# Row loads one body ahead, ScalarE for half of the weight copies, and lots of three and five batches

**Trace summary.** The page is one execution under the profiler, slowest core; times in us unless marked ns, Lnnn a source line. Parts: engine busy times, 40 slices in busy tenths (PEclk is TensorE's granted clock), DMA queues, the critical chain, the costliest instruction groups (busy, mean ns, idle before and its releaser), DMA issues. The chain is left out here.

```text
span 1007.5 us, 18830 instructions
## 1 busy us (share of the span) xinstructions
PE 814.3 (81%) x5585; PEld 608.3 (60%) x5585; DVE 654.5 (65%) x1525; ACT 479.2 (48%) x1001; POOL 421.3 (42%) x520
## 2 busy tenths in 40 slices
PE   2798716787626979999999999996458899999993
PEld 2566606787513545565656566545335799999862
DVE  4478644666756987777787777745731455568556
ACT  3375412222211556767676676773122365655520
POOL 3563667517337503233324332221067730174174
PEclk9899857999867999999999999995569899999997
DMA  5920014434314313213121312100012222233222
GB/s 161 363 68 1 32 47 136 120 104 135 95 68 135 102 30 97 72 54 101 39 94 35 105 63 64 32 1 0 0 43 74 71 87 72 78 107 96 80 58 73
DMA packets 82154, 80.44 MB, mean 80 GB/s; under 512 B 9856, under 2 KB 61758, under 8 KB 82110
## 3 DMA queue, kind: packets, MB, share of 16 engines
q1 hardware_dynamic: 73122, 62.68, 20.4%
q0 software_dynamic: 8192, 16.79, 5.6%
q10 hardware_dynamic: 796, 0.42, 0.2%
HBM read 41.06 MB, written 38.80 MB: 79 GB/s over the span
## 5 line engine op out<-in xcount | busy, mean ns | idle before, releaser
L1595 ACT ACTIVATE Pb<-ps,low 128x512 f32<-128x512 f32 x320 | 216.6, 689 | 133.2 <-PE ps L1694 87.6
L902 POOL DMA_INDIRECT YG<-yslots,slot x128 | 133.3, 1042 | 158.3 <-DMA yslots<-yb 88.2
L1473 DVE TENSOR_REDUCE m<-ps 128x4 f32<-128x1024 f32 x128 | 156.3, 1222 | 54.7 <-PE ps L1671 36.5
L1694 PE MATMUL ps<-Q,KZ 128*128 128x128 f32 (+3 forms) x512 | 172.2, 398 | 4.8 <-ACT Pb L1595 3.9
L390 POOL DMA_INDIRECT xslots<-XN,slot x128 | 125.4, 980 | 72.2 <-issue 37.6
L1397 POOL TENSOR_SCALAR_AFFINE_SELECT Pb<-Pb 128x512 f32<-128x512 f32 (+1 forms) x84 | 67.8, 807 | 190.6 <-ACT Pb L1595 190.0
L1239 PE MATMUL ps<-xT,wst 128*128 128x128 f32 x960 | 140.2, 285 | 5.9 <-DVE wst L1109 3.3
L1694 PEld LDWEIGHTS ps<-Q,KZ 128*128 128x128 f32 x512 | 93.0, 192 | 81.8 <-ACT Pb L1595 56.1
L1251 PE MATMUL ps<-wst,hb 128*128 128x128 f32 x960 | 137.1, 281 | 0.0
L1239 PEld LDWEIGHTS ps<-xT,wst 128*128 128x128 f32 x960 | 126.4, 201 | 7.3 <-DVE wst L1109 4.0
L1068 ACT ACTIVATE hb<-ps,upb 128x128 f32<-128x128 f32 x320 | 91.5, 369 | 76.9 <-PE ps L1239 76.9
(11 more groups left out here) (256 smaller groups left out, 1248.5 us busy)
## 6 DMA issues: line engine op xcount, KB each, us to landing
xt<-xslots SPq DMA_DIRECT2D x40, 256.0 KB
yslots<-yb SPq DMA_DIRECT2D x40, 256.0 KB, 2.4
terms<-high SPq DMA_DIRECT2D x32, 256.0 KB, 2.2
Q<-terms SPq DMA_DIRECT2D x128, 48.0 KB
KZ<-terms SPq DMA_DIRECT2D x128, 48.0 KB
xslots<-YG SPq DMA_DIRECT2D x2, 2560.0 KB, 11.7
terms<-low SPq DMA_DIRECT2D x16, 256.0 KB, 2.3
X<-in_L_attn_x_dram SPq DMA_DIRECT2D x4, 512.0 KB, 5.9
```

Of the source, the lines that this page charges most:

```text
L902: pool.indirect_dma_start(out=s.YG[:, TB * w + j, k, :], out_offset=None, in_=s.yslots[group][:, :], in_offset=bass.IndirectOffsetOnAxis(a ...
L1473: w = dve.tensor_reduce(top[:, :, (TB + 1, 3, TB, None, 1)[u]], ps.rearrange("p (t g k) -> p g t k", t=2, g=HG), AX.XY, ALU.max)
L1595: act.activation(Pb[:, NCH * (gg % 2) + c, :], bank(4 + c % 2), ACT.Exp, bias=s.low[:, :], scale=DH ** -0.5)\
L1694: w = pe.matmul(ps[:, col:col + T - kt * P], KZ[:, HG * gg + g, kt * P:kt * P + P], Q2[gg % 2][:, kt * P:T], start=True, stop=not masked)
```

**Starting point.**

| | us |
|---|---|
| time, median of 3 runs | 1008.38 (1006.87 to 1008.65) |
| profiled execution, its own time | 1009.49 |
| span of the profile | 1007.5 |
| PE busy | 814.3 (81%) |
| DVE busy | 654.5 (65%) |
| ACT busy | 479.2 (48%) |
| POOL busy | 421.3 (42%) |

**Computes.**

```python
x = x + lru_layer(layernorm(x))
x = x + ffn0(layernorm(x))
x = x + attention(layernorm(x))
x = x + ffn1(layernorm(x))

def ffn0(x):                     # tokens x: (4096, 128), E = 8, K = 2
    topv, topi = top_k(x @ router_w.T, 2)
    w = softmax(topv)
    for e in range(8):
        out += gate[:, e] * (gelu(x @ w1[e].T) @ w2[e].T)        # 128 -> 256 -> 128

def ffn1(x):
    top_scores, top_idx = top_k(sigmoid(x @ gate_w + bias), 2)   # then scaled to sum 1
    combined = sum over e of w[:, e] * 0.1 * (gelu(x @ up_w[e] + up_b[e]) @ down_w[e] + down_b[e])  # 128 -> 512 -> 128
    shared = (gelu(x @ sw_up + sb_up) @ sw_down + sb_down) * 0.1
    out = shared + combined
    return out / (max(abs(out)) + 1e-6)
```

**Patch.**

`GROUPS` goes from (4, 4) to (3, 5): lot 0 has four bodies and lot 1 six, instead of five and five. Lot 0 is routed one turn earlier in the recurrence stage (`RANK = GROUPS[0] + 2`), all its 12 tiles are scattered there (`FRONT_TILES`), and `GD = GROUPS[0]`, the number of shared batches ahead of the second layer's experts, becomes three. SyncE's queue takes loads and stores in turn by halves, the load of body n + 1 ahead of the store of body n - 1. ScalarE copies the first layer's `down` weights, two tiles ahead, where VectorE did so four tiles ahead. The second layer's copies stay on VectorE.

```diff
--- before.py
+++ after.py
@@ -26,7 +26,7 @@
 F1 = 4
 H, DH = 16, 8
 HG = 4
-GROUPS = (4, 4)
+GROUPS = (3, 5)
 NG = len(GROUPS)
 FIRST = [sum(GROUPS[:g]) for g in range(NG)]
 GS = [-(-(2 * TB * n + E - 1) // 8) * 8 for n in GROUPS]
@@ -391,7 +391,7 @@
                                     in_=s.XN[:, j, :], in_offset=None).then_inc(s.scattered[g], 16)
 
 
-TURN_TILES, FRONT_TILES = 3, 9
+TURN_TILES, FRONT_TILES = 3, 12
 
 
 def lru_block(nc, s, A, sem, sb):
@@ -985,32 +985,40 @@
     with nc.Block() as block:
         @block.sync
         def _(sp):
-            def loads(g, n):
-
-
-                i = n + BODY0[g]
+            def load(g, n, r):
+
+                wait_apart(sp, x_turned, 2 * (n + BODY0[g]) + (r + 1))
+                sp.dma_start(xt[r][:, :, :], xrows[g][:, bass.ds(BT * n + TB * r, TB), :]).then_inc(x_load[r], 16)
+
+            def store(g, n, r):
+
+                wait_apart(sp, yb_ready, 2 * (n + BODY0[g]) + (r + 3))
+                sp.dma_start(yrows[g][:, bass.ds(BT * n + TB * r, TB), :], yb[r][:, :, :]).then_inc(stored[r], 16)
+
+            def rows_in(g):
+                sp.wait_ge(scattered[g], 16 * 2 * TB * GROUPS[g] * (layer + 1))
+
+            rows_in(0)
+            for r in two:
+                load(0, 0, r)
+            for g in range(NG):
+
                 for r in two:
-
-                    wait_apart(sp, x_turned, 2 * i + (r + 1))
-                    sp.dma_start(xt[r][:, :, :], xrows[g][:, bass.ds(BT * n + TB * r, TB), :]).then_inc(x_load[r], 16)
-
-            def stores(g, n):
-
-                i = n + BODY0[g]
+                    load(g, 1, r)
+                    if g > 0:
+                        store(g - 1, GB[g - 1] - 1, r)
+                with sp.Fori(1, GB[g] - 1) as n:
+                    for r in two:
+                        load(g, n + 1, r)
+                        store(g, n - 1, r)
+                if g + 1 < NG:
+                    rows_in(g + 1)
                 for r in two:
-                    wait_apart(sp, yb_ready, 2 * i + (r + 3))
-                    sp.dma_start(yrows[g][:, bass.ds(BT * n + TB * r, TB), :], yb[r][:, :, :]).then_inc(stored[r], 16)
-
-            for g in range(NG):
-
-                sp.wait_ge(scattered[g], 16 * 2 * TB * GROUPS[g] * (layer + 1))
-                loads(g, 0)
-                if g > 0:
-                    stores(g - 1, GB[g - 1] - 1)
-                with sp.Fori(0, GB[g] - 1) as n:
-                    loads(g, n + 1)
-                    stores(g, n)
-            stores(NG - 1, GB[NG - 1] - 1)
+                    if g + 1 < NG:
+                        load(g + 1, 0, r)
+                    store(g, GB[g] - 2, r)
+            for r in two:
+                store(NG - 1, GB[NG - 1] - 1, r)
             if layer == 1:
 
                 for b in range(B):
@@ -1037,6 +1045,11 @@
         def _(act):
             act.sem_inc(gelu_done, RING)
 
+            def copy_down(i, t, e):
+
+                act.wait_ge(y_ready, BT * i + (t + 1))
+                act.copy(down[t % RING][:, :], W2[:, bass.ds(e, 1), :].rearrange("p e f -> p (e f)")).then_inc(down_ready, 1)
+
             def shared(b):
                 for c in range(NC):
                     act.wait_ge(sh_ready, NC * b + (c + 1))
@@ -1053,8 +1066,12 @@
                 act.wait_ge(exp_in, 1)
                 act.activation(s.top[:, 1, :], s.top[:, 1, :], ACT.Exp).then_inc(exp_ready, 1)
                 warm(act, s, 0, ACT.Gelu)
-
-            def body(i):
+                for t, e in enumerate(numbers(act, 0, 2)):
+                    copy_down(0, t, e)
+
+            def body(i, more=True):
+                if layer == 0:
+                    of_tile = numbers(act, BT * i + 2, BT if more else BT - 2)
                 if layer == 1:
                     of_tile = numbers(act, BT * i, BT)
                 for t in range(BT):
@@ -1068,11 +1085,17 @@
                             m = act.activation(hb[t % RING][:, c * P:c * P + P], psH[t % RING][:, c * P:c * P + P], ACT.Gelu,
                                                bias=s.upb[:, bass.ds(of_tile[t] * NC + c, 1)])
                     m.then_inc(gelu_done, 1)
-
-            with act.Fori(0, BODIES - 1) as i:
-                warm(act, s, i + (BODIES + B - 2 if layer else 1), ACT.Gelu)
-                body(i)
-            body(BODIES - 1)
+                    if layer == 0 and (t + 2 < BT or more):
+                        copy_down(i, t + 2, of_tile[t])
+
+            for start, end in ((0, GB[0] - 1), (GB[0] - 1, BODIES - 1)):
+                if layer == 0 and start:
+
+                    act.wait_ge(s.placed, NG)
+                with act.Fori(start, end) as i:
+                    warm(act, s, i + (BODIES + B - 2 if layer else 1), ACT.Gelu)
+                    body(i)
+            body(BODIES - 1, False)
             if layer == 1:
                 for b in range(GD, B):
                     shared(b)
@@ -1125,7 +1148,7 @@
                         turned(i + 1, 1)
                     if t + UPS < BT or more:
                         copy_up(i, t + UPS, of_tile[t + UPS - RING])
-                    if t + RING < BT or more:
+                    if layer == 1 and (t + RING < BT or more):
                         copy_down(i, t + RING, of_tile[t])
                     if t % TB == TB - 1:
                         outputs(i, t // TB)
@@ -1134,8 +1157,9 @@
                 of_tile = numbers(dve, 0, UPS)
                 for t in range(RING):
                     copy_up(0, t, of_tile[t])
-                for t in range(RING):
-                    copy_down(0, t, of_tile[t])
+                if layer == 1:
+                    for t in range(RING):
+                        copy_down(0, t, of_tile[t])
                 for r in two:
                     turned(0, r)
                 for t in range(RING, UPS):
```

**Forecast.** Three places were taken to bound the time: TensorE's row waits, Pool's scatters, then VectorE's placing and copies. First expert stage ends about 260 against 271.9, 11.5 us less; second layer cancels: 997 us, range 991 to 1002.

**After the run.** The edit saved 0.83% of the run time.

| | before | after |
|---|---|---|
| time, median | 1008.51 us (4 runs, 1006.87 to 1010.58) | 999.93 us (4 runs, 999.74 to 1001.26) |
| ratio after / before | | 0.9917, 95% interval 0.9896 to 0.9937 |
| span of the profile | 1007.5 us | 998.2 us |

The change made the kernel 0.8% faster, 8.6 us by the medians. The forecast was 997 us, 11.4 us less than the 1008.38 us known then.

A forecast was written before the change was run, and what follows sets the result against it.

The forecast's parts named there:

- Row waits: First expert stage: TensorE's waits for loaded rows, 2.25 to 3.83 us per body, would go; bodies take 8.0 us instead of 11.
- The earlier start: Start of the first expert stage: first expert matmul at 150 instead of 158.56, 8.5 us earlier, VectorE then bounding.
- The stand: Middle of body 3, first expert stage: TensorE idles from about 178 until 202 for lot 1's scatters, ending near 198.
- Behind the stand: First expert stage after TensorE's idling until 202: the remaining work ends at about 260, against 271.9.
- the rest of a body: First expert stage, after 202: what is left of body 3 takes 5 us.
- the lower clock: First expert stage, after TensorE's idling until 202: a lower clock costs 2 us.
- the body of 8.0 us: First expert stage: without row waits, 18 groups of 0.447 us make 8.0 us instead of 11; six follow body 3.
- the 2 us for the combines: End of the first expert stage: combines add 2 us to the six bodies of 8 us.
- ScalarE's share: First expert stage bodies: ScalarE's gelu (0.384 us) and a copy of like size fit into two groups (0.89 us).
- Second layer, gain and cost cancel: Second layer: gathers start 11 us earlier, but 40 instead of 32 at 1.38 us delay the last combine; no net change.

**Why the prediction was right in direction and 2.9 us too low.**

The main cause of the measured outcome is the order of the row loads, cut down by the uneven lots. With the new order alone the kernel took 989.89 us (ratio to the kernel before 0.9805, 0.9753 to 0.9856), 2% less than before. With all three parts it took 999.93 us (0.9917, 0.9896 to 0.9937). With the order and ScalarE's copies but equal lots it took 991.85 us (0.9809, 0.9767 to 0.9851), and with the order and the uneven lots but all copies on VectorE 997.87 us (0.9879, 0.9831 to 0.9927). So the order wins 2%, the uneven lots give back 0.7 to 1.1 points of it, about half, and the copies show no effect. The first expert stage, from its ranking matmul to attention, makes it a table:

| first expert stage, us | equal lots | lots of 3 and 5 |
|---|---|---|
| old order, copies on VectorE | 136.7 | 143.6 |
| new order, copies on VectorE | 119.2 | 129.3 |
| new order, copies shared with ScalarE | 118.5 | 129.5 |

**Row waits: right.** The prediction said that TensorE's waits of 2.25 to 3.83 us per body for loaded rows would go. They did: in the changed kernel one wait for rows is left in the stage, and with the order alone there are two, 17.46 us at the start and 2.02 us at the second lot.

**The earlier start: right.** 150 was forecast for the first expert matmul instead of 158.56, set by VectorE and no longer by the rows, and 149.32 was measured, behind a wait for VectorE. That POOL's scatters ahead of the stage keep their number is wrong, and harmless: they go from 18 to 24, begin about 10 us earlier and end at about the same time. All were lot 0's before, too; what changed is that its last scatter now starts at 130.77 and not at 151.53.

**The stand: right in kind, and it is the price of the lots.** The forecast was that the second lot's scatters, all behind its placing, would end near 198 and TensorE stand idle from 178 to 202, 24 us. The last scatter ended at 197.4 and TensorE stood 20.37 us, to 202.03. It reached the stand 3.7 us later than forecast, since bodies were slower, and that cost nothing. With equal lots POOL scatters on while the second lot is being placed, the rows are in by 196, and five bodies hang on them instead of six. Lots of three and five have the rows at 202 with six to go. Counted from the ranking matmul in the two kernels with the new order that have VectorE copy all weights, the rows come 3.7 us later (62.6 against 58.9 us) and the rest of the stage is 6.4 us longer (66.7 against 60.3): the 10.1 us by which 129.3 exceeds 119.2.

**Behind the stand: the terms that were mis-sized.** The prediction added 5 us for the rest of a body and 2 for the lower clock, 8.0 us for each of six bodies, and 2 us for the three combines among them. That is 57 us, to 259, where it wrote about 260. Measured to the last copy of results it was 63.1 us, to 265.1:

| behind the stand, us | forecast | changed kernel | without the register reads | all copies on VectorE |
|---|---|---|---|---|
| rest of the body | 7 | 6.3 | 6.2 | 5.8 |
| three bodies without a combine | 24 | 26.7 | 24.1 | 24.1 |
| three bodies with a combine | 26 | 30.1 | 31.9 | 33.3 |

Two terms failed. One is the body of 8.0 us. The prediction laid ScalarE's gelu and copy, 0.77 us together, beside TensorE's 0.89 us per tile and found room. That holds inside a body. It left out that ScalarE must now read eight expert numbers into registers at each body's start. It stands still for 2.15 us there, and TensorE then waits 0.3 to 1.0 us for the gelu: a body took 8.94 us, and 8.02 us with the reads taken out. The other and larger one is the 2 us for the combines: the three bodies that carry them took 6.1 us more than three of 8.0. In them TensorE waited 0.91, 0.68 and 1.25 us for VectorE, and 0.66 and 0.89 us for ScalarE. Here the reads were not what bound: without them the waits for VectorE grew to 1.85, 1.83 and 1.55 us, and the time behind the stand fell only from 63.1 to 62.1 us. In the kernel before, the same three bodies took 34.1 us, 1 us more than three of 11, so it seems that the row waits hid there what a combine costs.

**ScalarE's share: worth nothing here, for two reasons that cancel.** Without it VectorE keeps pace except in the last three bodies, where TensorE waits 1.8 to 2.8 us each. With it those waits shrink, and a wait of 0.3 to 1.0 us comes into most bodies. The Trainium skill (Perfetto Trace Analysis, Optimizing Scalar/DVE Operations) says that moving work to ScalarE may make sense where VectorE is saturated. In the kernel with the new order alone VectorE was busy 26.5 of 32 us (160 to 192 us) without TensorE once waiting for it, and 29.8 of 36 us in the bodies with a combine (217 to 253 us), where TensorE did wait. So the trace agrees as far as it goes, in that there was little to relieve; the waits told where, the busy share, 83% in both, did not.

**Second layer, gain and cost cancel: wrong by 3.4 us, and the wait it named was not there before.** The forecast was that gathers start 11 us earlier, that 40 instead of 32 take 11 us more, and that the last combine waits for them. Measured from the second layer's first scatter, they started 12.2 us earlier (209.4 against 221.6) and took 9.3 us more (53.4 against 44.1). In the kernel before, the last combine came straight behind another one on VectorE, 2.0 us after the last gather's end; in the changed kernel it waits 3.22 us for the gathers and comes 1.45 us after that end. The last combine moved 3.4 us in all. With the new order the uneven lots shorten this stage by about 2 us (269.2 against 271.0, both with VectorE's copies). Without it they do not (272.9 against 272.5), and against the changed kernel's start of the last combine the difference is 3.8 us: 2.2 us because gathers start later, with TensorE's waits for rows at 1.4 us in that stage and at none in the changed kernel, and 1.6 us because the clock fell to 0.52 near the end and TensorE's shared expert came after the gathers. Why the clock fell in that trace is open.

Together, by the traces: the first stage ended 6.8 us earlier where 11.5 were forecast, 4.7 us too little, 0.4 of it ahead of the stage; attention and the second routing took 0.9 us more; the second stage gave 3.4 us where nothing was forecast. That is 9.3 us against 11.5; the medians differ by 8.6, and these 0.7 us are the rest of the 2.9. So that the forecast came this near is in part luck: the error of the first stage is larger than the whole miss, and an opposite one in the second covered most of it. Attention took 455.7 to 461.0 us in the eight traces, though none of the edits changes its code, so the 0.9 us there are not put down to anything.

**What to carry to other kernels.**

When work is cut into lots that one slow engine has to feed, look at its last item, and count what hangs behind it: an earlier start for the first lot is worth nothing if a later and larger second lot waits for the same feeder. Here the split won 9 us at the start and brought a wait of 20 in the middle. Before work is moved to an idle engine, price not only its operations but what it needs to find its operands, as here eight register reads in each turn of a loop, at the one place where the next engine has no slack. A wait that is removed can have hidden another engine's work: price the stage again without it, as here the combines. And when three edits come together, time each alone: one of these was worth 2% by itself, one hid about half of that, and one did nothing.

**What the runs showed of the hardware.**

ScalarE stood 2.15 us before the first gelu of a loop body that began with eight register reads, and 0.45 us without them; an estimate from these two is about 0.21 us a read (1.7 divided by 8). The profile names TensorE's matmul as releaser in both cases; only the run without the reads showed what most of the gap was.

After the stand of 20.37 us TensorE ran at a granted clock of 0.50, the 1.2 GHz level, from 202 to 207 us: a group of four matmuls took 1.06 us there and 0.61 us before the stand and from 207 on, at 2.4 GHz. In the windows of the changed kernel:

```profile
202.00:207.00 5.00, 4.96 (x23) 4.97 (x24) 1.97 (x4) 1.48 (x4) 0.00 (x0) 0.50 0.58 171
207.00:220.00 13.00, 11.78 (x102) 11.41 (x102) 7.07 (x17) 7.21 (x23) 4.78 (x5) 0.99 0.47 131
```

The columns are the length, then busy us and count of PE, PEld, DVE, ACT and POOL, the granted clock, the DMA share and GB/s. In the first 5 us TensorE is busy all the time and gets 23 matmuls done; in the next 13 us it gets 102.
